# Who scales the main columns of the down projection's batches

## What was changed

For batches 2 to 7 the scaling of the main columns moves from VectorE to GpSimd, which waits until the batch two before has left its buffer V. VectorE keeps the exponents' mask, which in each body now stands behind the outliers' part and the addition instead of ahead of them.

```diff
             def _(pool):
                 pool.memset(least[:], -OFFSET).then_inc(S["least_ready"], 1)
                 pool.memset(A[:, :, I0:MT * P], 0.0).then_inc(S["pad_ready"], 1)
+                for b in range(2, B):
+                    u = b % 2
+                    pool.wait_ge(S["a_ready"], b - 1)
+                    pool.wait_ge(S["v_scaled"], b)
+                    pool.tensor_tensor(blocks(V[:, u]), blocks(H[:, b, 0:N]), bcast(inv[:, b, 0:N // BLK], BLK), ALU.mult)\
+                        .then_inc(S["v_scaled"], 1)
...
                 def enter(b, u):
 
-                    if not isinstance(b, int) or b >= 2:
-                        dve.wait_ge(S["a_ready"], b - 1)
-                    if isinstance(b, int) and b == 1:
+                    if b == 1:
 
                         dve.wait_ge(S["a_ready"], 1)
-                    dve.tensor_tensor(blocks(V[:, u]), blocks(H[:, b, 0:N]), bcast(inv[:, b, 0:N // BLK], BLK), ALU.mult)\
-                       .then_inc(S["v_scaled"], 1)
+                    if b < 2:
+                        dve.tensor_tensor(blocks(V[:, u]), blocks(H[:, b, 0:N]), bcast(inv[:, b, 0:N // BLK], BLK), ALU.mult)\
+                           .then_inc(S["v_scaled"], 1)
                     dve.wait_ge(S["v_scaled"], b + 1)
                     dve.tensor_scalar(E[u].bitcast(I32), V[:, u].bitcast(I32), EXPONENT, None, ALU.bitwise_and)\
                        .then_inc(S["exponents"], 1)
...
                 def body(dve, b, u, more):
                     if more:
                         leave(b + 1, 1 - u)
-                    if more >= 2:
-                        enter(b + 2, u)
                     if b == 0:
                         outliers_rounded(1)
...
                         outliers_left_rounded(1)
                     if b >= 1:
                         add(b - 1, 1 - u)
+                    if more >= 2:
+                        enter(b + 2, u)
```

## The computation

```python
def _fp8_block_qdq(v):
    vb = v.reshape(*lead, C // BLK, BLK)
    s = jnp.maximum(jnp.max(jnp.abs(vb), axis=-1, keepdims=True) / FP8_MAX, 1e-08)
    q = (vb / s).astype(jnp.float8_e4m3fn).astype(jnp.float32) * s
    return _ste(vb, q).reshape(*lead, C)

def _quant_act(x2d, reorder_index, select_num):
    g = jnp.maximum(jnp.max(jnp.abs(x2d)) / GSCALE_DIV, 1e-08)
    xr = (x2d / g)[:, reorder_index]
    n = xr.shape[1] - select_num
    normal = _fp8_block_qdq(xr[:, :n])
    outl = xr[:, n:]
    q1 = _fp8_block_qdq(outl)
    q2 = _fp8_block_qdq(outl - q1)
    A = jnp.concatenate([normal, q1, q2], axis=1)
    return (A, g)
...
    h = jax.nn.silu(gate) * up
    Am, gm = _quant_act(h, ri_mid, SELECT)      # h: 1024 x 1376, SELECT = 128
    y = Am @ Wd.T * gm
```

## The kernel as it stood

| what | value |
|---|---|
| time, median of 3 | 1255.6 us (1253.37 to 1257.01) |
| profiled execution's own time | 1256.03 us |
| span of the profiled execution | 1254.2 us |
| busy over the span: TensorE, VectorE, ScalarE, GpSimd | 93%, 75%, 53%, 25% |
| VectorE busy in 530 to 580 us, by tens | 9.69, 9.72, 9.62, 9.78, 9.77 of 10 |
| TensorE busy in the same | 9.79, 9.79, 9.07, 7.41, 9.79 of 10 |
| GpSimd busy from 510 to 610 us | 0 |
| TensorE's first turn of batches 1 to 7 starts at | 529.55, 539.57, 549.58, 560.59, 574.77, 584.78, 594.80 us |
| VectorE's outliers' parts in bodies 0, 1, 2 | 528.40 to 531.45, 538.32 to 541.11, 549.36 to 553.87 us |
| an addition to X with its statistics (batch 2: 562.12 and 562.89 us) | 0.74 + 0.69 us |
| TensorE's matmuls with 512 columns right after 564.00 us; from 569.24 us on | 0.60 to 0.63, starts 0.43 apart; 0.39, starts 0.23 apart |
| last addition to X in the stage starts at | 607.11 us |

### Its profile

How to read it: one execution, slowest core, us unless ns; L and a number is a source line. 1 busy time by engine, 2 the same in 40 slices (tenths; PEclk the granted TensorE clock), 3 DMA queues, 4 the chain that set the end, 5 groups by cost and what they waited for, 6 DMA issues and landing times.

```text
span 1254.2 us, 19475 instructions
## 1 busy us (share of the span) xinstructions
PE 1162.4 (93%) x6749; PEld 991.9 (79%) x6749; DVE 942.3 (75%) x1830; ACT 666.8 (53%) x1197; POOL 313.2 (25%) x284
## 2 busy tenths in 40 slices
PE   7899999777889996889779999999999999999988
PEld 7688887566668885667678888888888888888866
DVE  5576765778678886997467787878777878777885
ACT  5577775356421110633356666666666666676641
POOL 2656564576200000000211121211111111111122
PEclk9899999899789999899899999999999999999999
DMA  6000000443000000100211222222222222221212
GB/s 218 1 1 1 0 0 1 140 133 103 32 26 1 1 0 18 73 1 0 89 35 60 72 65 64 68 57 76 64 69 65 69 64 73 60 73 55 61 34 76
DMA packets 42928, 65.76 MB, mean 52 GB/s; under 512 B 14032, under 2 KB 16976, under 8 KB 42848
## 3 DMA queue, kind: packets, MB, share of 16 engines
q1 hardware_dynamic: 40256, 56.27, 15.3%
q0 software_dynamic: 2592, 8.46, 2.4%
HBM read 58.48 MB, written 6.09 MB: 51 GB/s over the span
## 4 chain that ended last, share of the span: by engine, by line
PE 47%; DVE 2%; DMA 1%; ACT 1%; issue 0%; SPq 0%; DVEq 0%
PE ps L31 15%; PE ps L32 15%; PE ps L33 14%; PE ps L1935 1%; PE ps L1936 1%; PE ps L1915 1%; PE ps L39 1%; DMA stage<-in_Wqkv 0%; DMA over_sums<-den_row 0%; DVE SW L2171 0%; PE ps L1989 0%; DVE X L2303 0%; DVE QT1l L2182 0%; DVE ATl L2226 0%; DMA spread<-sums 0%
## 5 line engine op out<-in xcount | busy, mean ns | idle before, releaser
L2126 ACT ACTIVATE E<-ps 128x512 f32<-128x512 f32 x64 | 38.2, 597 | 132.2 <-PE ps L33 132.0
L576 POOL TENSOR_TENSOR PTl<-PT,PTh 128x512 fp32r<-128x512 f32 x64 | 82.2, 1287 | 54.6 <-ACT PTh L504 54.6
L2062 ACT ACTIVATE SW<-ps 64x512 f32<-64x512 f32 x128 | 76.1, 594 | 8.1 <-DVE T L2166 5.1
L2315 DVE TENSOR_TENSOR E<-E,bias 128x512 f32<-128x512 f32 x64 | 44.2, 691 | 37.8 <-ACT E L2126 37.8
L31 PE MATMUL ps<-XTh,Wi0h 128*128 128x256 f32 x256 | 72.6, 284 | 0.0
L33 PE MATMUL ps<-XTh,Wi1l 128*128 128x256 f32 x256 | 72.4, 283 | 0.0
L32 PE MATMUL ps<-XTl,Wi1h 128*128 128x256 f32 x256 | 72.4, 283 | 0.0
L33 PE MATMUL ps<-XTh,Wi0l 128*128 128x256 f32 x256 | 72.4, 283 | 0.0
L32 PE MATMUL ps<-XTl,Wi0h 128*128 128x256 f32 x256 | 72.4, 283 | 0.0
L31 PE MATMUL ps<-XTh,Wi1h 128*128 128x256 f32 x256 | 72.3, 282 | 0.0
L2166 DVE TENSOR_TENSOR T<-ps,rope_q 128x512 f32<-128x512 f32 x64 | 44.2, 690 | 33.8 <-PE ps L33 33.5
(11 more groups left out here) (367 smaller groups left out, 4109.5 us busy)
## 6 DMA issues: line engine op xcount, KB each, us to landing
over_sums<-den_row SPq DMA_DIRECT2D x64, 256.0 KB, 3.7
stage<-in_Wqkv SPq DMA_DIRECT2D x30, 384.0 KB, 4.2
stage<-in_Wo SPq DMA_DIRECT2D x28, 256.0 KB, 4.0
ctx_in<-in_ctx SPq DMA_DIRECT2D x8, 256.0 KB, 5.5
X<-in_x SPq DMA_DIRECT2D x1, 2048.0 KB, 10.7
w_down_quantized<-H SPq DMA_DIRECT2D x8, 256.0 KB, 2.0
wdT<-w_down_quantized SPq DMA_DIRECT2D x2, 1024.0 KB, 6.3
out_x<-X SPq DMA_DIRECT2D x8, 256.0 KB, 2.0
```

The source lines that it names most:

```text
L576: pool.tensor_tensor(by_group(PTs[1], g), by_head(PT[:, g % 2]), by_group(PTs[0], g).bitcast(F32), ALU.subtract).then_inc(pt_lo, 1)
L2062: act.activation(SW[to * HF:(to + 1) * HF], psQ(half)[(1 - to) * HF:(2 - to) * HF], ACT.Copy)\
L2315: dve.tensor_tensor(E[:].rearrange("p (j q) -> p j q", j=J1), E[:].rearrange("p (j q) -> p j q", j=J1), bias[:].unsqueeze(1).broadcast_to( ...
```

## Forecast, written ahead of the run

In the down stage VectorE was taken to set the pace in batches 0 to 2, TensorE from 564 us. Terms +0.1, +4 and about +1.3 summed to +5.4 us: 1261.0 us predicted, range 1255.5 to 1266.0.

## Measured

The kernel now needs 0.55% more time.

The changed kernel took 1261.4 us (median of 4, 1257.43 to 1262.0) against 1255.36 us before (median of 4, 1253.37 to 1257.01). The ratio is 1.0055 with a 95% interval of 1.0038 to 1.0071: slower by 4.8 to 8.9 us.

What follows compares the result with a forecast made beforehand.

Steps and rivals of the forecast that it cites:

- The saved 1.45 us of scaling are spent on a wait of about 1.4 us for ScalarE's step: Down stage, batches 2 to 7: VectorE's saved 1.45 us goes on waiting about 1.4 us; rounding starts at the same times.
- TensorE waits more for the low part ATl in batches 1 to 3, by 1.5, 1.1 and 2.6 us, and then no more: Down stage: TensorE's waits become 1.5, 1.1, 2.6 us, before 0, 0, 0.6; none in batch 4, before 2.4.
- The end moves by 0.1 us, or by 1.6 if slow matmuls follow the wait: Down stage's end: +0.1 us from TensorE's moved waits, or +1.6 if slow matmuls follow the new wait too.
- slow matmuls: TensorE's matmuls in the down stage after the 2.37 us wait: 0.63 against 0.39 us; perhaps after the new wait too.
- GpSimd costs about 1 us for each of four scalings, 4 us: Down stage: GpSimd's scaling falls on VectorE's outlier operations, about 1 us for each of four ahead of the last binding wait.
- The three terms: Sum for the down stage: +0.1 us end shift, 4 us GpSimd, about 1.3 us more; +5.4 us.
- The other side of the forecast: Down stage: engines hardly hinder, step hides; VectorE gains 1.45 us in three batches, TensorE's waits shrink; 1252 us; faster 0.06.

## Afterwards

### Why the prediction was right

The main cause of the measured loss: the change saves VectorE 1.45 us in a batch and brings it two costs, of which the saving covers only one. The first is a hold-up: while GpSimd scales a batch's columns, VectorE's operation on SBUF data that comes next stands still. In the changed kernel this lengthened four operations that lie on the path of the stage by 0.63, 2.00, 2.00 and 1.95 us, 6.6 us together. The second is a wait of 1.40 us in each batch for ScalarE's step, since the exponents' mask now stands directly ahead of the rounding. The changed kernel's ratio to the old time is 1.0055 (1.0038 to 1.0071).

With either cost taken away the loss was gone. With GpSimd's scaling cut to 16 of 1248 columns and nothing else changed, the ratio was 1.0009 (0.9995 to 1.0022). With the mask left at its old place and all of GpSimd's scaling kept, it was 1.0002 (0.9988 to 1.0015). Each cost without the saving was a loss: the new order alone made the kernel 0.57% slower, and an extra GpSimd scaling beside the kernel before, for which no other engine waited, 0.82%. Set the saving against the wait, and the loss is the hold-up's, 6.6 us, as it is told below; set it against the hold-up, and the loss is the new order's.

- *The saved 1.45 us of scaling are spent on a wait of about 1.4 us for ScalarE's step.* Right. The wait was 1.40 us in each batch, and with next to no GpSimd work batch 4's rounding began 33.73 us after batch 1's, against 33.74 before. With the new order alone, where no saving stands against the wait, this distance was 38.21 us and the kernel 0.57% slower.
- *TensorE waits more for the low part ATl in batches 1 to 3, by 1.5, 1.1 and 2.6 us, and then no more.* The pattern held: the waits moved from batch 4 into batches 1 to 3. With next to no GpSimd work the waits were 0.94, 0.79 and 2.51 us; in the changed kernel, with the hold-ups on top, 4.66, 1.33 and 4.50 us. None followed in batch 4, and from 568.74 us on TensorE started a batch every 10.0 us, as forecast.
- *The end moves by 0.1 us, or by 1.6 if slow matmuls follow the wait.* They did: the granted clock was 0.50 in the 5 us behind the 4.50 us wait, and with next to no GpSimd work 0.53 from 558.80 to 562.40 us, shortly after a wait of 2.51 us. Without the hold-ups the stage was 1.29 us longer in the trace and the kernel 1.1 us by the ratio, whose interval takes in zero. The forecast for this part had been 1.4, of which 1.3 seems to stand for the slow matmuls, without a reason for that share of the 1.5. In the changed kernel the stage lost 9.05 us from batch 1's rounding to TensorE's first turn of batch 7, 6.57 of it ahead of batch 4's rounding and 9.05 - 6.57 = 2.48 us behind it.
- *GpSimd costs about 1 us for each of four scalings, 4 us.* The mechanism was right, the size was not: this is the term that was mis-sized. An operation that meets GpSimd near the start of its scaling stands still for nearly the whole of it, 2.0 us and not 1, and the four came to 6.6 us. The row behind the estimate, 1.64 us in place of 0.74, was of an operation that met a GpSimd one 0.73 us after its start, so only the remainder was paid. The scaling's own time, estimated at 2.3 us from 1.06 us for 512 columns, was 2.32; in proportion to that row it would have been 2.6, so the estimate holds a fixed part that was not given.

The Trainium skill, in "SBUF — State Buffer", section "Who interferes with whom", has the rule, there for VectorE's modes that use both of its ports: "Whoever issues first gets the shared pair for the whole instruction; the other **fully blocks** (not throttle)." The traces agree, and show the same for operations with two SBUF operands: the held operations ended 0.3 to 0.7 us behind GpSimd's, the rounding of 1.46 us 1.3 us behind, and GpSimd's took 3.40 us instead of 2.32 where VectorE had begun first.

The three terms had come to 0.1 + 4 + 1.3 = 5.4 us. The medians differ by 6.0 us and the ratio says 4.8 to 8.9. The stage in the one pair of traces lost 9.05 us, so that the near agreement with the median owes something to luck: the GpSimd term was too small by 2.6 us, and why the kernel's loss is less than the stage's in that pair stays open.

The other side of the forecast, 1252 us with engines that do not hinder each other and a hidden step, was half tried. With the exponents left at their old place the step was hidden and GpSimd still scaled; the hold-up of 2.1 us against 1.49 us saved made VectorE slower, by 2.55 us up to batch 4's rounding. That did not reach the end: TensorE, which got ATl early again, waited 2.43 us once in place of 2.37, and the kernel took 1253.68 us against 1253.84. Engines that hinder each other little, on which that side also rested, no run showed.

### What to carry to other kernels

Work moved from VectorE to GpSimd saved nothing here, as it ran beside VectorE operations on SBUF data: price it at nearly the whole GpSimd operation (2.0 to 2.1 us of hold-up by one of 2.32 us, for the 1.45 us saved), not at zero. Whether it pays where VectorE waits or reads PSUM no run here tried. An operation that hands its result to another engine and needs an answer should be issued as early as its inputs allow, with independent work between: the old place of the exponents hid a 1.40 us round trip that the new one exposed. Two changes made together can hide each other's price: run alone, the new order was 0.57% slower and GpSimd's scaling made no difference, so neither half was a gain. And time lost on an engine counts only where another waits for it: 2.55 us more on VectorE cost nothing once ATl came early.

### What the runs showed of the hardware that was not expected

Not only operations with two SBUF operands are held by GpSimd. The mask, with one SBUF input, was held too: 2.43 us instead of 0.43, and 2.81 instead of 0.81. The addition to X with an operand in PSUM and the statistics of X were not. The timeline of the changed kernel in batch 5 shows all three against one scaling, which ran from 561.57 to 563.89 us:

```profile
561.43 0.75 DVE L1619 SCALAR_TENSOR_TENSOR X<-ps,g,X 128x512 f32<-128x512 f32 x1
561.57 2.32 POOL L1400 TENSOR_TENSOR d_V<-H,rhb 128x1248 f32<-128x1248 f32 x1 [12.06 <-DVE d_A L1574]
562.22 0.69 DVE L1621 BATCH_NORM_STATS2 stats<-X 128x6 f32<-128x512 f32 x1
562.83 1.73 DVE L1545 TENSOR_SCALAR H<-d_V 128x1248 int32<-128x1248 int32 x1
```

The addition and the statistics kept their 0.75 and 0.69 us and GpSimd its 2.32; the mask, at 1.73 instead of 0.79 us, ended 0.67 us behind GpSimd.
